# A four-layer graph network: ScalarE's order and the engine of two constant adds changed in two stages

### What does this kernel compute?

```
h = relu(layernorm(x));  x = x + std_of_messages(h, src, dst)        # layer 0
h = relu(layernorm(x));  x = x + gat_layer(h, ...)                   # layer 1
h = relu(layernorm(x));  x = x + segment_sum(w * h[src], dst)        # layer 2
h = relu(layernorm(x));  x = x + relu(gcn(h, src, dst) @ W + b)      # layer 3

gat_layer(x):
    conv = mean over 5 heads of segment_sum(softmax weight * (x Wl)[src]) + conv_bias
    y = layernorm(x + conv) * g + b          # first norm
    z = y + (y @ fc_w + fc_b) @ fc1_w + fc1_b
    return layernorm(z) * g1 + b1            # second norm
```

### What does the change do?

In the dense stage GpSimd makes XB, once for each half chunk, between the gathers: after every add it issues two gathers of XS and three of XD; the reload of X also waits for the add. VectorE's add is gone there. In the joined stage VectorE makes XB itself (one more instruction at the end of its tail), and GpSimd only scatters. ScalarE's square root of the messages' variance moves ahead of its copies of rows 3 to 7 of the chunk. The split of the gathers over earlier stages changes: 112 instead of 104 tiles of XS are gathered before the dense stage, and 85 instead of 95 tiles of RO in the stage of means and squares, the rest in the stage behind it.

```diff
-        XS_EARLY, RO_SQUARES = 104, 95
+        XS_EARLY, RO_SQUARES = 112, 85
         XD_DENSE = 130
...
                         last_row = pool.to_reg(N - 1)
-                        gather_tiles(pool, XS, x, srcG, XS_EARLY, NT, last_row, s_g)
-                        gather_tiles(pool, XD, x, dstG, 0, XD_DENSE, last_row, s_g)
+                        pool.sem_inc(q["xb_used"], 2)
+                        for w in range(2 * NCH):
+                            c, k = w // 2, w % 2
+                            if k == 0:
+                                pool.wait_ge(s_l[c % 2], (c // 2 + 1) * 32)
+                            pool.wait_ge(q["xb_used"], w + 1)
+                            pool.tensor_tensor(q["XB"][0:NP, k], X[0:NP, c % 2, k * G:(k + 1) * G, :],
+                                               bc(cD[0:NP, 0, :], 1, [NP, G, D]), ALU.add).then_inc(q["xb_ready"], 1)
+                            lo, hi = XS_EARLY + 2 * w, min(XS_EARLY + 2 * w + 2, NT)
+                            gather_tiles(pool, XS, x, srcG, lo, max(lo, hi), last_row, s_g)
+                            lo, hi = 3 * w, min(3 * w + 3, XD_DENSE)
+                            gather_tiles(pool, XD, x, dstG, lo, max(lo, hi), last_row, s_g)
...
                                 sp.wait_ge(s_x, c - 1)
+                                sp.wait_ge(q["xb_ready"], c * 2 - 2)
                                 node_dma(sp, X[0:NP, u], nodes(x_v, c), s_l[u])
...
                             tail_dve(eng, step, q, w, k, flags, X[0:NP, u, k * G:(k + 1) * G, :],
-                                     R[0:NP, 1 - u, k * G:(k + 1) * G, :], 0, p=NP)
+                                     R[0:NP, 1 - u, k * G:(k + 1) * G, :], p=NP)
...
                             tail_dve(eng, step, q, w, u, (one, two, three),
                                      XD[:, bass.ds(w * G, G), :] if one else None,
-                                     XD[:, bass.ds(w * G - 2 * G, G), :] if three else None)
+                                     XD[:, bass.ds(w * G - 2 * G, G), :] if three else None, 0)
...
-                        pool.sem_inc(q["xb_used"], 2)
-                        for w in range(NCH + 3):
-                            v = w - 3
+                        for v in range(NCH):
                             for j in range(G):
-                                if j == G // 2 and w < NCH:
-                                    pool.wait_ge(q["xb_used"], w + 1)
-                                    pool.tensor_tensor(q["XB"][:, w % 2], XD[:, w * G:(w + 1) * G, :],
-                                                       bc(cD[:, 0, :], 1, [P, G, D]), ALU.add).then_inc(q["xb_ready"], 1)
-                                if v < 0:
-                                    continue
...
                             tail_act(eng, q, w, u, (one, two, three),
-                                     between=lambda part: rows(eng, w - 3, 1 - u, part) if four else None)
-                            if four:
-                                rows(eng, w - 3, 1 - u, 2)
+                                     between=lambda part: rows(eng, w - 3, 1 - u, 0) if four and part == 0 else None)
                             if three:
                                 eng.wait_ge(s_v, w - 1)
                                 eng.activation(nms[:, 3, :], nms[:, 2, :], ACT.Sqrt, bias=eps[:, 0:1],
                                                scale=1.0 / D).then_inc(s_sd, 1)
+                            if four:
+                                rows(eng, w - 3, 1 - u, 1)
+                                rows(eng, w - 3, 1 - u, 2)
```

More of the change, by code:

```diff
@@ L888, in turn @@
                             w = (i * 2 + u) * 2 + k
-                            step.turn(w, TAIL_STEPS, flags[2] and (flags[0] or k == 0))
+                            step.turn(w, TAIL_STEPS - 1, flags[2] and (flags[0] or k == 0))
                             if flags[0] and k == 0:
@@ L2148, in turn @@
                                 message(eng, w - 3, 1 - u)
-                            step.turn(w, TAIL_STEPS - 1, three and (one or two))
+                            step.turn(w, TAIL_STEPS, three and one)
                             tail_dve(eng, step, q, w, u, (one, two, three),
                                      XD[:, bass.ds(w * G, G), :] if one else None,
-                                     XD[:, bass.ds(w * G - 2 * G, G), :] if three else None)
+                                     XD[:, bass.ds(w * G - 2 * G, G), :] if three else None, 0)
                             if one and not last_turn(i, u):
```

### Where does the old version spend its time?

One profiled execution on the slowest core, in us unless ns is written; L12 is line 12 of the kernel. 1 busy time (PEld: TensorE's weight loads), 2 busy tenths in 40 slices (PEclk: granted clock), 3 DMA queues, 4 the chain that ended last, 5 costly groups with the idle time before them and its releaser, 6 DMA issues. The chain is left out here.

```text
span 3580.8 us, 51632 instructions
## 1 busy us (share of the span) xinstructions
PE 2118.3 (59%) x13100; PEld 1558.9 (44%) x13100; DVE 2429.5 (68%) x4833; ACT 1054.2 (29%) x2655; POOL 2063.1 (58%) x1847
## 2 busy tenths in 40 slices
PE   2658777836734258888850588666666621114874
PEld 1225555534534246666630577555455411113552
DVE  7988888886757539999962889576666634443221
ACT  2984444421100035555520244222222200000000
POOL 4837773076757027777720455336666647773776
PEclk9999999957955579999975899887777755556886
DMA  2113332112245511111111100123333353343210
GB/s 100 20 24 74 81 81 70 46 28 73 84 131 182 150 27 32 31 29 31 31 44 1 36 0 0 24 60 59 59 58 58 48 161 101 111 115 74 66 65 30
DMA packets 155875, 223.42 MB, mean 62 GB/s; under 512 B 87605, under 2 KB 102521, under 8 KB 154146
## 3 DMA queue, kind: packets, MB, share of 16 engines
q1 hardware_dynamic: 80462, 174.94, 15.9%
q0 software_dynamic: 68544, 33.77, 8.2%
q10 hardware_dynamic: 6804, 13.97, 1.0%
HBM read 164.63 MB, written 63.98 MB: 64 GB/s over the span
## 5 line engine op out<-in xcount | busy, mean ns | idle before, releaser
L2177 POOL DMA_INDIRECT TT<-XS,idY x200 | 333.5, 1667 | 202.8 <-ACT XS L2192 129.3
L478 POOL DMA_INDIRECT XD<-in_x_dram,dstG x200 | 218.8, 1094 | 205.7 <-POOLq L86 142.1
L1640 POOL DMA_INDIRECT XS<-T,riI x200 | 230.6, 1153 | 183.8 <-POOLq L86 147.4
L1972 POOL TENSOR_TENSOR l1e_Gd<-XS,LG 128x320 f32 (+1 forms) x200 | 168.8, 866 | 281.4 <-POOLq L1964 168.1
L478 POOL DMA_INDIRECT XS<-in_x_dram,srcG x200 | 237.7, 1188 | 113.4 <-issue 60.5
L2310 POOL DMA_INDIRECT XS<-TT,gI x200 | 228.2, 1141 | 104.7 <-issue 61.7
L478 POOL DMA_INDIRECT RO<-RT,srcG x200 | 227.3, 1136 | 82.5 <-issue 60.9
L2470 POOL DMA_INDIRECT out_dram<-l3c_R,dstS x200 | 212.8, 1064 | 87.0 <-issue 62.0
L931 PE MATMUL l3a_en_ps<-M,l3a_en_sfl 128*2 (+1 forms) x400 | 46.6, 309 | 320.6 <-DVEq L2332 320.6
L1656 POOL TENSOR_TENSOR l1c_Y<-l1c_Y,attB 128x320 f32<-128x320 f32 x200 | 163.5, 818 | 94.6 <-ACT l1c_Y L1699 93.2
L632 PE MATMUL dn_blank<-ones 128*128 128x512 bf16 x798 | 203.9, 389 | 8.4 <-PEq L86 8.4
(11 more groups left out here) (454 smaller groups left out, 6387.6 us busy)
## 6 DMA issues: line engine op xcount, KB each, us to landing
l0e_S<-srcP SPq DMA_DIRECT2D x25, 576.0 KB
l0c_s_S<-dstP SPq DMA_DIRECT2D x25, 512.0 KB
l0e_s_S<-dstP SPq DMA_DIRECT2D x25, 512.0 KB
l1c_S<-dstP SPq DMA_DIRECT2D x50, 256.0 KB
l1g_S<-dstP SPq DMA_DIRECT2D x25, 512.0 KB, 4.8
XS<-srcP SPq DMA_DIRECT2D x25, 512.0 KB, 4.0
l3c_s_S<-dstP SPq DMA_DIRECT2D x25, 512.0 KB
M<-in_x_dram SPq DMA_DIRECT2D x25, 448.0 KB
```

The costliest lines, as they stand in the source:

```text
L478: pool.indirect_dma_start(out=to[:, t_, :], out_offset=None, in_=table, in_offset=bass.IndirectOffsetOnAxis(ap=index[:, t_:t_ + 1], axis=0 ...
L1640: pool.indirect_dma_start(out=XS[:, t_, :], out_offset=None, in_=T1, in_offset=bass.IndirectOffsetOnAxis(ap=riI[:, t_:t_ + 1], axis=0), bo ...
L1972: last = eng.tensor_tensor(Gd[:, hf % 2, j, :, :], XS[:, bass.ds(t_, 1), :].broadcast_to([P, H, D]), LG[:, 1, bass.ds(t_, 1), :].rearrange ...
L2177: pool.indirect_dma_start(out=TT, out_offset=bass.IndirectOffsetOnAxis(ap=idY[:, t_:t_ + 1], axis=0), in_=R[:, v % 2, j, :], in_offset=Non ...
```

### What were the times without the change?

| what | value |
|---|---|
| median of 3 runs | 3574.16 us |
| the profiled execution's own time | 3582.51 us |
| its span | 3580.8 us |
| busy, VectorE (DVE) | 2429.5 us (68%) |
| busy, TensorE (PE) | 2118.3 us (59%) |
| busy, GpSimd (POOL) | 2063.1 us (58%) |
| busy, ScalarE (ACT) | 1054.2 us (29%) |
| dense stage's constant add on VectorE, L827 | 50 times, 273.5 to 707.0 us |
| joined stage's constant add on GpSimd, L2169 | 25 times, 2319.2 to 2848.3 us |
| joined stage's scatters on GpSimd, L2177 | 200 times, 2364.8 to 2909.5 us |

### What happened to the run time?

Faster: a run takes 2.6% less time than it did.

The kernel after the change took 3479.70 us (median of 4 runs, 3472.32 to 3491.34); before, on the same chips, 3572.11 us (4 runs, 3568.85 to 3576.22). The ratio is 0.9744, with a 95% interval of 0.9714 to 0.9774: 92 us less.

A forecast was written before the change was run, and what follows sets the result against it. VectorE was taken to set the joined turn, with GpSimd as next limit, and to limit the dense stage; 3574 - 95 (joined) + 8 (dense) = 3487 us, with a range of 3456 to 3525 us.

The forecast's parts named there:

- the one that was named first: Joined stage: VectorE waits 5.77 us a turn for the root behind ScalarE's copies; an earlier root gains 5 us.
- The root and the joined add: Joined stage: a turn falls from about 21.5 to 17.7 us, 3.8 us over 25 turns, 95 us less.
- The failed term: Joined stage: GpSimd is the next limit at 16.3 us a chunk; with loads colliding with scatters, 17.7 us a turn.
- GpSimd's add in the joined stage: Joined stage: its overlap costs VectorE's tiny operation some 0.9 us, which goes; VectorE's own add costs 0.69 us.
- The dense stage: VectorE loses its 0.69 us add but stalls about as much; GpSimd needs 9.0 us a turn; 5 to 10 us more.
- The moved gathers: Gathers shifted between stages: they cost nothing visible, and no term in the sum.

### Why was the prediction right, and which of its steps were wrong?

The time came out at 3479.7 us, where 3487 us was forecast, inside the range. The main cause is the one that was named first. The joined stage is a loop of one turn for each of 25 chunks of rows with edges. In each turn VectorE stood still until ScalarE had copied all of a chunk's rows out of PSUM and then made a square root, and with the root ahead of most copies it no longer has to wait for them. With the root's move alone the kernel took 3520.8 us against 3564.2 us, 43 us less, the largest part. Three of the sizes were wrong, though: the joined stage gave less than forecast, the dense stage gave time back instead of costing some, and the moved gathers gave time too. That these cancelled, so that the total came within 7 us, was luck.

**The root and the joined add: right in kind, too large.** The forecast was 95 us, from 3.8 us in each of 25 turns. By the stage's length in the trace it was 68 us, and by the runs 43 us for the root alone and 23 us for the add's move alone. The gain of a full turn was near the forecast: the 22 turns in which every part of the loop runs took 22.5 us each before and 18.8 us after, 3.7 us less. Both levels were read a microsecond too low, as 21.5 and 17.7 us; the first was GpSimd's busy and idle time shared out over 25 chunks, with the shorter last turns in it.

The failed term is the pace of the scatters, the 200 small transfers, eight a chunk, with which GpSimd adds the sums to the table. The forecast took GpSimd's busy time and its idle time that isn't ScalarE's, 16.3 us a chunk, and allowed the turn 17.7 us, with VectorE by itself at 16.5 us. The train of scatters took 476.6 us for 25 chunks, 19.1 us a chunk, and the stage ends with the train. By the starts in the timeline, the last scatter of a chunk came 24 to 28 us behind the last row copy in the middle of the stage, where it came 9 to 10 us behind it before. Only two scatters may be under way, so a landing that takes longer stops the train. These waits grew from 25.6 to 62.9 us. The longest landing was nearly as long before (6.0 us) as after (6.6 us), so part of these waits was hidden before, in the time in which the train waited for rows.

Two runs show it. With half of the scatters left out the kernel after was 57 us faster. With the two 512 KB loads of each turn left out, the scatters all kept, it was 37 us faster, and the waits for landings fell to 2.9 us. In both, a full turn took 17.7 us, about what VectorE needs by itself. So after the change the joined stage is bound by scatters that the loads delay. They cost about 1.2 us in each full turn, 26 us over the 22. And since they lag behind, the stage's end is longer: from the reciprocal of VectorE's last turn to the next stage it took 100.4 us instead of 88.3 us. So 81 us were gained in the full turns, and 12 us of them were given back at the end.

The Trainium skill, page "DMA: Bandwidth & Descriptors", section "Queues, rings and completion order", states that each DMA engine goes round between the queues it has work for, a packet at a time. By that a load under way on another queue would delay a scatter's landing; the traces agree, with a longest landing of 6.6 us beside the loads and 4.8 us without them.

**GpSimd's add in the joined stage: right.** The stall that GpSimd's add gave VectorE was read as 0.9 us a turn. With the add's move alone, 0.7 us of it went at the tiny multiplication behind the reciprocal, and VectorE's busy time in the stage fell by 0.9 us a turn, its own new adds left aside. What was undervalued is that VectorE's own add costs nothing as long as it waits for the root anyway: the move alone gave 23 us in 25 turns, 0.9 us a turn, not the difference of 0.2 us.

**The dense stage: wrong.** 5 to 10 us more were forecast, because GpSimd's add would hold VectorE up by about as much as VectorE's own add took, and because gathers and add would take GpSimd 9.0 us a half chunk. With the dense part alone the kernel took 3544.7 us against 3564.2 us, 20 us less. The stall was 0.26 us in each of the 50 half chunks (125x512 elements each) where 0.69 us of work and 0.15 us of gap ahead of it went away. The reason is what stands beside the add: it starts right behind VectorE's last operation of the tail, the next one is a reduction of 0.69 us that isn't touched, and only the tiny operation behind it waits for the add's end. In the joined stage before, a reciprocal of 0.20 us stood beside the add and then an operation with two inputs from SBUF, with more than a microsecond of the add still to come. No run moved this add to another place in the stage, but with the root's move alone the joined stage's add met both kinds in one trace. In three turns it ran beside the first reduction of the norms, which kept 0.68 us, and the tiny operation behind that took 0.79 us instead of 0.17 us; in six turns it ran beside a 128x1024 comparison with two inputs, which took 3.2 to 3.6 us instead of 1.23 us. The add itself takes 1.27 us in the dense stage, not 1.86 us: in the joined stage before, its recorded span began 0.57 us before the scatter ahead of it ended (2620.35 + 1.56 = 2621.91 us against 2621.34 us). With 1.27 us and five gathers of 1.40 us GpSimd needs about 8.3 us, and from one add to the next it was 8.16 us in the timeline. That just fits VectorE, which took 8.27 us from one first reduction to the next in the mean.

The Trainium skill, page "SBUF — State Buffer", section "Who interferes with whom", states that on trn2 a reduction of VectorE never contends with GpSimd, while an operation in a two-port mode, or one with two SBUF inputs beside a GpSimd operation that reads SBUF, contends with it, and in a two-port mode whoever comes second blocks until the other is done. The traces agree: beside the add the reduction kept 0.69 us and the tiny tensor_scalar went from 0.17 to 0.71 us, ending with the add. In one half chunk, though, the tiny operation's recorded start was 0.16 us ahead of the add's and it took 1.47 us all the same, so by the records it isn't always the second that is held up.

**The moved gathers: wrong.** They were put down as worth nothing. With 85 instead of 95 tiles gathered in the stage of means and squares (the loop of layer 0 that makes the means and the squared differences), and nothing else changed, the kernel took 3552.6 us against 3565.1 us, 12 us less: before, GpSimd's last gather of the stage was issued at 981.65 us, when VectorE had been done since 977.9 us, and the next step's loads were issued at 993.16 us only, against 980.47 us with ten gathers fewer. So the next step waited for the gathers, though when the last one landed isn't in the trace. The sign was in the profile before: VectorE's wait of 22.42 us ahead of the next step, in which only short loads and 3 us of matmuls lie.

The sum of the parts run alone, 43 + 23 + 20 + 12 = 98 us, is near the whole, 92 us. What stays open is why the train of scatters took 8 us less than reckoned with the root alone, and why the same dense stage took from 430.9 to 438.2 us in four executions; neither was tried.

### What carries over to other kernels?

When the wait that sets a turn is removed, the price of the next limit can't be read from idle time it had before: waits for landings were partly hidden in other idle time, 25.6 us then and 62.9 us later. Count, for a train of transfers with few allowed under way, how long the slow landings are and what else is transferring then. Take the length of a turn from the turns that have all of the work, not from a sum over the stage. And what an operation moved to GpSimd costs VectorE depends on what VectorE runs beside it: look at which instruction comes right behind the signal that starts it, and if you can, have a reduction there, which kept its 0.69 us here. Where a stage ends in a barrier, look at which engine's last instruction comes before it: here it was GpSimd's gather, at 981.65 us, and not VectorE, which was done at 977.9 us.

### What did the runs show of the hardware?

- A scatter's landing took 3.2 us in the median. Beside two 512 KB loads a turn the longest took 6.6 us (7.4 us with the root's move alone), and without the loads 4.8 us.
- GpSimd's 125x512 f32 add takes 1.27 us beside a VectorE reduction that keeps its 0.69 us. A tiny 125x8 tensor_scalar of VectorE that meets it takes 0.63 to 0.73 us instead of 0.17 us, and 1.47 us in one half chunk where its recorded start was ahead of the add's.
- A 128x1024 f32 comparison of VectorE with two inputs (L2139) took 3.2 to 3.6 us in the six turns in which it met GpSimd's 128x512 add in its first microsecond, and 1.23 us without it.
- A recorded span of GpSimd can begin while the instruction ahead of it is still under way there: 1.86 us were recorded for a 128x512 add right behind a scatter, and 1.26 us for the same add with nothing ahead of it.
